# One plain float32 unit of four instead of two, zeros in TensorE's pauses, and shifted attention steps

## The diff under test

Whole units per block go from two to one in all 20 blocks, with buffers to suit (12 split slots instead of 10, 4 whole slots instead of 8). 12 units instead of 16 are prepared ahead of the loop. Exponentials of all query blocks but the last come one step later, and VectorE's low part of the outputs comes in a step of its own (`OUT_LOW`). TensorE multiplies zeros at three more places: ahead of the first context product, around the transposes of the second norm, and around those of the third.

```diff
-WT_SLOTS = 10
+WT_SLOTS = 12
-WHOLE_SLOTS, TURN_SLOTS = 8, 4
+WHOLE_SLOTS, TURN_SLOTS = 4, 4
-PREPARED = 16
+PREPARED = 12
-WHOLE_MOST, WHOLE_LEAST, FIRST_Q, LAST_DENSE = 2, 2, 4, 4
+WHOLE_MOST = 1
-WARM_UP = 7
+WARM_UP, WARM_FIRST, WARM_NORM, WARM_LAST = 7, 6, 6, 9
...
-                when[k, EXP] = when[k, SCORE] + 1
+                when[k, EXP] = when[k, SCORE] + (1 if k == ("q", NQ - 1) else 2)
...
                 when[k, OUT] = min(when[k, VALUES] + 3, start - 1)
+                when[k, OUT_LOW] = min(when[k, OUT] + 1, start - 1)
...
-            def warm_up(n):
+            def warm_up(n, out):
                 for _ in range(n):
-                    nc.tensor.matmul(warm_out[:], warm[:, 0:P], warm[:], start=True, stop=True)
+                    nc.tensor.matmul(out[:], warm[:, 0:P], warm[:], start=True, stop=True)
...
             transpose_row_tile(TB - 1)
+            warm_up(WARM_FIRST, bank[4])
...
             late_values(NCTX - 1)
+            warm_up(WARM_NORM, bank[2])
             transpose_norm(1)
+            warm_up(1, bank[2])
...
             pe.wait_ge(aT_ready, NQ)
+            warm_up(WARM_LAST, bank[3])
             transpose_norm(2)
+            warm_up(1, bank[3])
...
-                for kind, i in due(step, OUT):
+                for kind, i in due(step, OUT_LOW):
                     a = i % ATT_SLOTS
                     dve.wait_ge(aT_hi_ready, i + 1)
```

More of the change, by code:

```diff
@@ L67, in whole_units @@
             return 0
-        most = i < FIRST_Q if kind == "q" else i >= NQ - LAST_DENSE if kind == "dense" else True
-        return WHOLE_MOST if most else WHOLE_LEAST
+        return WHOLE_MOST
     whole = [u % TB < whole_units(u // TB) for u in range(NU)]
@@ L109, in perceiver_layer_kernel @@
         aT_full = sb("aT_full", [P, ATT_SLOTS, WHOLE_MOST, P])
-        aT_hi = sb("aT_hi", [P, ATT_SLOTS, TB - WHOLE_LEAST, P], F32R)
-        aT_lo = sb("aT_lo", [P, ATT_SLOTS, TB - WHOLE_LEAST, P], F32R)
+        aT_hi = sb("aT_hi", [P, ATT_SLOTS, TB - WHOLE_MOST, P], F32R)
+        aT_lo = sb("aT_lo", [P, ATT_SLOTS, TB - WHOLE_MOST, P], F32R)
         warm = sb("warm", [P, BW], BF16)
@@ L174, in perceiver_layer_kernel @@
         tp_of = [bank[5] if u == TB - 1 else tp[u % TP_BANKS] for u in range(NC)]
-        warm_out = bank[4]
         x_scores = bank[3:3 + NCTX]
@@ L272, in perceiver_layer_kernel @@
         QK = [k for k in PROJ if k[0] != "v"]
-        COPY, XPOSE, SCORE, EXP, PROBS, VALUES, OUT = range(7)
+        COPY, XPOSE, SCORE, EXP, PROBS, VALUES, OUT, OUT_LOW = range(8)
         when = {}
@@ L512, in _ @@
             pe.wait_ge(warm_ready, 1)
-            warm_up(WARM_UP)
+            warm_up(WARM_UP, bank[4])
             pe.wait_ge(consts_ready, CONSTS)
```

## The program it belongs to

```python
x = x + xattn(layernorm(x), ctx)          # softmax(q @ ctx.T) @ ctx, x 128x512, ctx 2048x512
qkv = layernorm(x) @ w_qkv.T              # w_qkv 6144x512 float32
attn = causal_softmax(q k.T / sqrt(128)) @ v
x = x + attn @ w_dense.T                  # w_dense 512x4096 float32
n = layernorm(x)
x = x + (silu(n @ W_gate.T) * (n @ W_up.T)) @ W_down.T   # 1792 wide, float16 weights
```

## Baseline

| | before |
|---|---|
| median time | 166.12 us |
| profiled execution's own time | 167.56 us |
| span of its profile | 165.5 us |
| TensorE busy | 154.4 us (93%) |
| VectorE busy | 101.2 us (61%) |
| ScalarE busy | 84.2 us (51%) |
| GpSimd busy | 54.2 us (33%) |

### Profiler output for the unedited kernel

How to read it: one execution, slowest core, us unless ns; L and a number is a source line. 1 busy time by engine, 2 the same in 40 slices (tenths; PEclk the granted TensorE clock), 3 DMA queues, 4 the chain that set the end, 5 groups by cost and what they waited for, 6 DMA issues and landing times.

```text
span 165.5 us, 2302 instructions
## 1 busy us (share of the span) xinstructions
PE 154.4 (93%) x767; PEld 106.5 (64%) x771; DVE 101.2 (61%) x196; ACT 84.2 (51%) x202; POOL 54.2 (33%) x54
## 2 busy tenths in 40 slices
PE   7969999999599999999999999999999983999993
PEld 2758877447256757766686776667586662345992
DVE  2386869986558495778787869777743235213332
ACT  3165558632206664692937658282847100996320
POOL 5100000769104444374473808356364101000000
PEclk9999999999969999999999999999999999699999
DMA  5999999999999999999999999999999000000001
GB/s 146 330 349 337 224 222 226 224 224 225 225 230 227 242 254 257 263 263 265 253 246 251 244 238 223 117 262 228 269 217 225 1 0 0 0 0 4 0 0 63
DMA packets 66443, 31.34 MB, mean 189 GB/s; under 512 B 23040, under 2 KB 64256, under 8 KB 66432
## 3 DMA queue, kind: packets, MB, share of 16 engines
q1 hardware_dynamic: 66432, 31.20, 90.2%
HBM read 25.43 MB, written 0.26 MB: 155 GB/s over the span
## 4 chain that ended last, share of the span: by engine, by line
PE 82%; issue 7%; DMA 2%; DVE 2%; ACT 2%; POOL 2%; SPq 0%; POOLq 0%; ACTq 0%
PE bank L452 19%; PE bank L603 8%; PE bank L404 7%; PE bank L499 6%; PE bank L468 6%; PE bank L470 6%; PE bank L469 6%; PE bank L547 5%; PE bank L564 3%; PE bank L384 3%; DMA raw<-in_ctx 2%; PE bank L508 2%; PE bank L626 2%; PE bank L624 2%; POOL wt_lo L359 2%
## 5 line engine op out<-in xcount | busy, mean ns | idle before, releaser
L359 POOL TENSOR_TENSOR wt_lo<-turned_split,wt_hi 128x512 fp32r<-128x512 f32 x40 | 50.4, 1279 | 70.0 <-ACT wt_hi L656 69.9
L656 ACT ACTIVATE wt_hi<-turned_split 128x512 fp32r<-128x512 f32 x40 | 24.7, 630 | 1.1 <-DVE turned_split L786 1.1
L452 PE MATMUL bank<-turned_whole,xT_full 128*128 128x512 f32 x48 | 24.6, 632 | 0.3 <-ACT xT_full L693 0.3
L786 DVE STREAM_TRANSPOSE turned_whole<-raw 128x512 f32<-128x512 f32 x34 | 22.6, 681 | 1.9 <-PE bank L452 1.8
L786 DVE STREAM_TRANSPOSE turned_split<-raw 128x512 f32<-128x512 f32 x34 | 22.5, 682 | 0.0
L727 ACT ACTIVATE p_sb<-bank,s_negmax 128x128 f32<-128x128 f32 x32 | 11.3, 365 | 19.7 <-DVE s_negmax L883 19.7
L468 PE MATMUL bank<-wt_hi,xT_hi 128*128 128x512 f32 x34 | 15.7, 462 | 0.0
L452 PE MATMUL bank<-turned_whole,aT_full 128*128 128x512 f32 x28 | 14.1, 592 | 0.0
L603 PE MATMUL bank<-ffn_wt,raw 128*128 128x512 f16 (+1 forms) x64 | 14.0, 378 | 0.2 <-ACT raw L662 0.2
L793 DVE TENSOR_TENSOR wt_lo<-bank,wt_hi 128x512 fp32r<-128x512 f32 x16 | 10.6, 686 | 5.6 <-ACT wt_hi L648 5.6
L470 PE MATMUL bank<-wt_hi,xT_lo 128*128 128x512 f32 x34 | 13.4, 394 | 0.0
(11 more groups left out here) (126 smaller groups left out, 281.6 us busy)
## 6 DMA issues: line engine op xcount, KB each, us to landing
raw<-in_L_attn_w_qkv SPq DMA_DIRECT2D x36, 256.0 KB, 6.6
raw<-in_L_attn_w_dense SPq DMA_DIRECT2D x32, 256.0 KB, 5.5
raw<-in_ctx SPq DMA_DIRECT2D x3, 1024.0 KB, 9.8
ffn_wt<-in_L_attn_w_qkv SPq DMA_DIRECT2D x12, 256.0 KB, 6.9
raw<-in_ctx SPq DMA_DIRECT2D x4, 256.0 KB, 4.1
x_sb<-in_x SPq DMA_DIRECT2D x1, 256.0 KB, 2.8
out<-raw SPq DMA_DIRECT2D x2, 128.0 KB, 1.8
ffn_wt<-in_L_ffn_W_gate SPq DMA_TRANSPOSE x1, 14.1
```

The source lines that it names most:

```text
L359: nc.gpsimd.tensor_tensor(wt_lo[:, n_split[u] % WT_SLOTS, :], turned(u), wt_hi[:, n_split[u] % WT_SLOTS, :].bitcast(F32), ALU.subtract).th ...
L452: nc.tensor.matmul(dst[:], full, turned(u), start=first, stop=False).then_inc(unit_used, 1)
L656: nc.scalar.activation(wt_hi[:, n_split[u] % WT_SLOTS, :], turned(u), ACT.Copy).then_inc(turned_hi_ready, 1)
L786: nc.vector.transpose(turned(u).rearrange("p (j b) -> p j b", b=32), part).then_inc(unit_turned, 1)
```

## Expected

The prediction took TensorE to bound the loop of 20 weight blocks and summed 166.1 - 3.1 (split units) - 1.7 - 1.1 (zeros) + 0.7 (set aside) = 160.9 us, between 159.2 and 164.8; faster 0.86, same 0.05, slower 0.09.

## Measured

The kernel now needs 1.0% more time.

The changed kernel takes 168.31 us (median of 6 executions, 167.91 to 169.32) where the kernel before takes 166.39 us beside it: a ratio of 1.0103, 95% interval 1.0055 to 1.0152, or 1.9 us more. The forecast was 160.9 us. The profiled execution after took 168.18 us, with a span of 166.4 us. The spans differ by 0.9 us only, because the profiled execution of the kernel before (167.56 us) lies 1.2 us above its median.

The account below looks back on a forecast made before the run.

Parts of the forecast that it names:

- A plain unit that becomes a split one saves 0.155 us, 3.1 us in all: In the loop of 20 weight blocks, one unit a block changes from 0.855 us to about 0.70 us: 3.1 us less.
- The zeros give back 1.7 and 1.1 us: Zeros during TensorE's waits ahead of the loop and at the end keep its clock up, saving up to 1.7 and 1.1 us.
- The 0.7 us set aside for late zeros and for work of ScalarE at the end: An allowance of 0.7 us added to the forecast time, for late zeros and ScalarE's work at the end staying in place.
- TensorE bounds the loop, since the other engines are at most 75% busy: From 80 to 120 us TensorE is over 99% busy, VectorE about 75%, ScalarE 62%, GpSimd 53%; TensorE bounds the loop.
- GpSimd was named as the danger: In the loop, a third low part makes GpSimd's work 3.84 us of a block of about 4.35 us.
- The prediction's bad case: Half of GpSimd's 36 us waiting stays; 25.6 us of low parts find 18 us; loop grows 7.4 us, to about 167.6.
- the four turn buffers tie VectorE closer to GpSimd: In the loop, with 12 units prepared, four turn buffers hold 1.3 blocks and tie VectorE closer to GpSimd; no size given.

## Review

### Why the prediction was wrong

The main cause of the measured slowdown: with three split units a block, VectorE, ScalarE and GpSimd wait for each other in a round of 10.04 us per query block, where TensorE's own work is 9.22 us. The round is a burst of six low parts on GpSimd (7.50 us) and a gap of 2.54 us. It has two links from GpSimd back to itself through VectorE. VectorE's turns wait until low parts free one of the four turn buffers (14.5 us in all), and the row maxima stand behind them in its queue. And VectorE's small multiplication of the row maxima ends only when GpSimd's running low part ends (0.99 us instead of 0.17 us). The exponentials start behind it, and the next high part that GpSimd needs comes behind the exponentials on ScalarE. With that multiplication moved to ScalarE and nothing else the changed kernel takes 163.07 us instead of 168.31 us; with six instead of four buffers for turned units it takes 162.50 us; with two plain units again 165.48 us. With the exponentials one step earlier, as in the kernel before, the multiplication took 0.17 us in the median, and yet the round lasted 10.09 us and the kernel 168.32 us. VectorE's turns waited longer for GpSimd there (22.3 us), so the turn buffers can close the round without a slow multiplication.

- **A plain unit that becomes a split one saves 0.155 us, 3.1 us in all: right in size, lost on the way.** A block of keys took 3.39 us instead of 3.54. With six turn buffers, where TensorE is busy for 20.0 us of the 20 from 80 us on, the period of two blocks is 9.22 us instead of 9.55 us, 0.165 us a block, and the loop from the first transposed keys to the last product takes 83.1 us (50.74 to 133.83) instead of 85.8 us. In the changed kernel it takes 90.1 us.
- **The zeros give back 1.7 and 1.1 us: right for the profiled execution, too much for the median.** In the kernel before the granted clock was 0.54 from 44.8 to 48.5 us and from 140.9 to 144.0 us, near the lower of its two levels (1.2 of 2.4 GHz), behind waits of TensorE of 1.7 and 2.6 us that a few transposes break; with zeros in these waits it is 1.00 in both places. The stretch behind the first pause fell from 6.56 to 4.55 us, of which about 0.3 us is the new form of two units; the one from the last product to the end fell from 28.3 to 26.9 us. The 0.7 us set aside for late zeros and for work of ScalarE at the end do not show. But the forecast takes the gains off the median, and they were read from an execution of 167.56 us with a mean granted clock of 0.979. Of the kernel before, two later executions at 0.979 took 167.6 us and eight at 0.987 to 0.990 took 165.7 to 166.9 us. By an estimate from these times the median execution had about 1.2 us less to gain (167.56 less 166.39). With six turn buffers, where the loop is as short as forecast, the time is still 1.6 us above the forecast of 160.9 us.
- **TensorE bounds the loop, since the other engines are at most 75% busy: the step that failed.** The forecast took it that TensorE would stay full at about 4.35 us a block, since GpSimd needs only 3.84 us. After the change a query block's period is 10.04 us, 0.82 us more than TensorE's work, while VectorE is busy for 81%, GpSimd for 75% and ScalarE for 65%. A busy share says nothing about a round through several engines: GpSimd's 7.50 us were not too long for 9.22 us, but 7.50 us and the 2.54 us until it was fed again were. Counted by the starts of plain units, the loop is 7.0 us longer than with six buffers: 3.3 us in the four periods from 79.5 to 119.7 us, 1.6 us at the first query block and 1.7 us behind the last period. In these two places TensorE waits for the same ScalarE (1.35 us for exponentials, 1.74 us for copied projections).
- **GpSimd was named as the danger, with the wrong mechanism.** The prediction's bad case had GpSimd run out of room in the sum over the loop, and came out at 167.6 us (160.9 and 7.4 make 168.3; the sum leaves out the 0.7 us set aside elsewhere), near the measured 168.3 us by accident. GpSimd did not run out of time: it still waits 23.4 us for high parts between 44 and 138 us. With the multiplication moved, the same number of low parts fits into 9.25 us per query block. The prediction also said that the four turn buffers tie VectorE closer to GpSimd; that tie is one of the two links, but it was given no price.
- **Rows of the kernel before that the prediction leaves out.** There the same multiplication lasts 170 ns in the median but 782 ns at the most: it already met a running low part three times in eight (0.47, 0.77 and 0.78 us). With 20 more low parts it met one every time. And ScalarE already stood still for 2.5 us on average (19.7 us in 8 waits) ahead of the exponentials, with high parts queued behind. Both rows point at links of the round.
- **The later exponentials and the 12 prepared units are not the cause by themselves.** With the exponentials put back the time is 168.32 us; with two plain units, and these two left in, the loss is gone (165.48 us). What 16 prepared units would do beside one plain unit was not run.

The Trainium skill, in "SBUF — State Buffer", section "Who interferes with whom", says of VectorE's two-port modes (which a `tensor_scalar` between SBUF tensors can enter) and GpSimd: "Whoever issues first gets the shared pair for the whole instruction; the other fully blocks (not throttle)." This case's traces agree: the multiplication that started at 88.26 us, behind a low part that started at 87.94 us, ended at 89.25, 0.03 us behind that low part's end at 89.22. Which mode the multiplication ran in, no trace shows.

What stays open: with two plain units the executions fall in two groups, around 164.3 and 165.8 us, and the one trace, of the first group, does not show why. Two other traces show a difference of that size ahead of the loop. With the multiplication on ScalarE and with six turn buffers, four transposes ahead of the first context product took 1.06 us where they took 0.60 us in the change, though the granted clock reads 1.00 there, and the loop began at 45.92 and 46.16 us instead of 44.91 us. The fastest executions of these two kernels took 1.4 and 1.2 us less than the traced ones. That this is what parts the groups is not shown.

### What to carry to other kernels

When a change moves work to an engine that is half idle, don't ask only whether its busy time fits: follow who feeds it, who waits for it, and whether that closes a round through the queue in which each engine takes its instructions in order; the round's length (burst and gap) stands against the period of the bounding engine. Look for a short instruction on such a round whose longest duration is far above its median. A round can be opened at its cheapest link: here two more buffers, or one 128 x 4 operation on another engine, were worth 5 to 6 us. And take a gain off the time of the execution in which it was read, not off the median of others.

### What the runs showed of the hardware

In the five kernels in which VectorE multiplies 128 x 4 float32 numbers in SBUF by a constant, 17 of the 40 multiplications ran while GpSimd stood idle and took 0.17 us. The other 23 started while GpSimd ran a subtraction of 128 x 512, took between 0.29 and 1.26 us, and ended within 0.05 us of the end of that subtraction. The same multiplication by ScalarE took 0.20 us in all eight rounds (198 to 207 ns), each beside a running subtraction of GpSimd.
